# Reordering TensorE's slot in a tiled attention loop, and one quarter of V loaded earlier

## The edit

TensorE's slot s becomes: transposes of tile s-2, both score halves of tile s, the projection, the V product. The projection is written as two matmuls of 64 output partitions each, beside each other in the array, where it was one of 128. ScalarE takes the late half's exponential first, then the copy of the transposes, then the early half's exponential. SyncE loads the quarter of V that a head needs first (place 0) before it issues the exchange of the head's group 0; the other three stay behind.

```diff
+                    late=(not opens or s >= 2) and s <= TILES + 1,
...
                 next_q(b, h, 2)
+                load_v(b, h, 0)
                 exchange(b, h, 0)
                 load_wo(b, h, 0)
-                for place in range(GT):
+                for place in range(1, GT):
                     load_v(b, h, place)
...
             def transpose(s):
-                tile = s["tile"] - 1
+                tile = s["tile"] - 2
                 pe.wait_ge(late_exp, tile + 1)
                 wait_pos(pe, copied, tile)
                 if s["out"]:
                     wait_pos(pe, added, s["out"][0] * GT + s["out"][2])
...
-                                               prob[:, (s["s"] - 1) % 2, t * P:(t + 1) * P], keep["ident"][:, :])
+                                               prob[:, s["s"] % 2, t * P:(t + 1) * P], keep["ident"][:, :])
...
                 wait_pos(pe, added, n)
-                if s["turn"]:
-                    pe.wait_ge(copied, s["tile"])
-                nc.tensor.matmul(ps[:, TURN_BANK, 0:D], oT[:, g % 2, j * P:(j + 1) * P], wo[:, g // 2, :],
-                                 start=True, stop=True).then_inc(projected, 1)
+                if s["late"]:
+                    pe.wait_ge(copied, s["tile"] - 1)
+                for side in (0, DH):
+                    last = nc.tensor.matmul(ps[side:side + DH, TURN_BANK, 0:D],
+                                            oT[:, g % 2, j * P + side:j * P + side + DH], wo[:, g // 2, :],
+                                            start=True, stop=True)
+                last.then_inc(projected, 1)
 
             def body(b, h, s):
+                if s["late"]:
+                    transpose(s)
                 if s["scores"]:
                     score(s, 0)
-                if s["turn"]:
-                    transpose(s)
-                if s["scores"]:
                     score(s, 1)
...
             def body(b, h, s):
+                if s["scores"]:
+                    exponent(s, 1)
                 if s["turn"]:
                     take(s)
                 if s["scores"]:
-                    exponent(s, 1)
                     exponent(s, 0)
```

## What the kernel has to compute

```python
Q = einsum('btd,hkd->bthk', x, W_Q) + b_Q      # K and V in the same way
scores = einsum('bqhk,bshk->bhqs', Q, K) / sqrt(64)
attn = softmax(scores, axis=-1)
out_h = einsum('bhqs,bshk->bqhk', attn, V)
return einsum('bqhk,hdk->bqd', out_h, W_O) + b_O
```

## The kernel as it stood

| what | value |
|---|---|
| time, median of 3 | 3404.74 us (3401.21 to 3408.04) |
| profiled execution, its time / its span | 3403.59 us / 3402.1 us |
| PE, DVE, ACT busy over the span | 96%, 82%, 52% |
| from 1400 to 2000 us: PE, DVE busy; DMA share | 589.10, 566.05 us of 600; 0.94 |
| from 2600 to 3300 us: PE, DVE busy; DMA share | 697.08, 672.63 us of 700; 0.87 |
| PE instructions in these two stretches | 2614 in 600 us, 3115 in 700 us |
| one slot, first score matmul to first score matmul | 4.87 us (2016.40 to 2021.27) |
| the slot in which a group's first V product runs | 5.12 us (2006.41 to 2011.53) |
| mean granted clock | 0.988 of full speed |

### Profiler output for the unedited kernel

How to read it: one execution, slowest core, us unless ns; L and a number is a source line. 1 busy time by engine, 2 the same in 40 slices (tenths; PEclk the granted TensorE clock), 3 DMA queues, 4 the chain that set the end, 5 groups by cost and what they waited for, 6 DMA issues and landing times.

```text
span 3402.1 us, 51752 instructions
## 1 busy us (share of the span) xinstructions
PE 3279.5 (96%) x13443; PEld 1719.3 (51%) x13444; DVE 2775.1 (82%) x3431; ACT 1761.3 (52%) x3013; POOL 1118.7 (33%) x1347
## 2 busy tenths in 40 slices
PE   7799998997999999999999999999999999999998
PEld 3354444554555555555555555555555555555553
DVE  8613443336999999999999998999999999999996
ACT  4312410434555555556556565655666556666553
POOL 4677760114555555555545454440000000000000
PEclk9899999998999999999999999999999999999999
DMA  8614876666999999999999999998888888888886
GB/s 309 247 62 166 309 232 168 228 228 179 250 242 241 250 239 246 238 243 251 248 244 249 242 246 237 247 267 233 225 221 214 223 222 228 218 223 223 210 224 169
DMA packets 348743, 777.67 MB, mean 229 GB/s; under 512 B 130541, under 2 KB 182520, under 8 KB 340112
## 3 DMA queue, kind: packets, MB, share of 16 engines
q1 hardware_dynamic: 315664, 708.30, 76.5%
q0 software_dynamic: 33024, 68.71, 7.8%
HBM read 238.22 MB, written 161.61 MB: 118 GB/s over the span
## 4 chain that ended last, share of the span: by engine, by line
PE 63%; SPq 6%; DMA 3%; DVE 2%; issue 1%; ACT 0%; ACTq 0%; DVEq 0%
PE at_ps L1026 26%; PE at_ps L1056 24%; PE at_ps L1069 7%; SPq L918 6%; PE at_ps L1039 6%; DMA at_v<-v_rows 3%; DVE at_blocks L1147 1%; DVE at_half_max L1131 1%; ACT at_prob L1104 0%; SPq L909 0%; DMA at_moved<-at_blocks 0%; DVE at_acc_second L1173 0%; ACT at_turned_sb L1092 0%; DVE at_acc L1155 0%; DVE at_acc L1173 0%
## 5 line engine op out<-in xcount | busy, mean ns | idle before, releaser
L1104 ACT ACTIVATE at_prob<-at_ps,at_neg_max 128x1024 f32<-128x1024 f32 x1024 | 1132.5, 1111 | 917.6 <-DVE at_neg_max L1136 879.5
L1131 DVE TENSOR_REDUCE at_half_max<-at_ps 128x1 f32<-128x1024 f32 x1024 | 1241.3, 1214 | 100.5 <-PE at_ps L1026 37.7
L1026 PE MATMUL at_ps<-ahead_k_hl,ahead_q_hh 128*128 128x512 f32 x2048 | 909.6, 444 | 6.8 <-PEq L594 6.8
L1147 DVE STREAM_TRANSPOSE at_blocks<-at_prob 128x1536 f32<-128x1536 f32 x512 | 905.4, 1768 | 0.0
L1026 PE MATMUL at_ps<-ahead_k_hl,ahead_q_ll 128*128 128x512 f32 x2048 | 812.1, 397 | 0.0
L1056 PE MATMUL at_ps<-at_moved,at_v 128*64 128x512 f32 x3072 | 746.0, 606 | 4.1 <-DMA at_moved<-at_blocks 4.1
L1026 PEld LDWEIGHTS at_ps<-ahead_k_hl,ahead_q_hh 128*128 128x128 f32 x2048 | 387.5, 189 | 463.5 <-issue 415.3
L1026 PEld LDWEIGHTS at_ps<-ahead_k_hl,ahead_q_ll 128*128 128x128 f32 x2048 | 390.7, 191 | 46.8
L978 POOL TENSOR_SCALAR ahead_gu<-ahead_gu,at_g_gain 128x256 f32<-128x256 f32 x256 | 236.6, 924 | 431.5 <-DMA ahead_gu<-ye,at_g_index 391.9
L1092 ACT COPY at_turned_sb<-at_ps 128x512 f32<-128x512 f32 x512 | 302.4, 591 | 126.3 <-PE at_ps L1039 110.5
L1056 PEld LDWEIGHTS at_ps<-at_moved,at_v 128*64 128x64 f32 x3072 | 186.7, 136 | 351.8 <-issue 347.3
(11 more groups left out here) (119 smaller groups left out, 2283.3 us busy)
## 6 DMA issues: line engine op xcount, KB each, us to landing
at_moved<-at_blocks SPq DMA_DIRECT2D x2048, 192.0 KB
ahead_k_hl<-k_parts SPq DMA_DIRECT2D x64, 1024.0 KB, 7.9
ahead_q_hh<-q_parts SPq DMA_DIRECT2D x128, 256.0 KB, 5.9
ahead_q_ll<-q_parts SPq DMA_DIRECT2D x128, 256.0 KB, 6.2
xbuf<-pr_zeros SPq DMA_DIRECT2D x32, 512.0 KB, 5.0
q_parts<-pr_part_hi SPq DMA_DIRECT2D x64, 256.0 KB, 2.2
q_parts<-pr_part_lo SPq DMA_DIRECT2D x64, 256.0 KB, 2.4
k_parts<-pr_part_hi SPq DMA_DIRECT2D x64, 256.0 KB, 2.2
```

Source lines behind the costliest of these rows:

```text
L1026: last = nc.tensor.matmul(ps[:, bank, :], q[:, g % 2, j * P:(j + 1) * P], k_hl[:, side, c * CH:(c + 1) * CH], start=first, stop=not first)
L1104: nc.scalar.activation(prob[:, i % 2, half * 1024:(half + 1) * 1024], ps[:, banks[0]:banks[1], :].rearrange("p b c -> p (b c)"), ACT.Exp, ...
L1131: nc.vector.tensor_reduce(half_max[:, i % 2, half:half + 1], ps[:, banks[0]:banks[1], :], AX.XY, ALU.max).then_inc(max_step, 1)
L1147: nc.vector.transpose(blocks[:, parity, :, j, :, :].rearrange("p c t k -> p t c k"), prob[:, (s["s"] - 1) % 2, 0:MOVED * P].rearrange("p ( ...
```

## A guess before measuring

The prediction took TensorE to bound attention, VectorE only just behind, with a new 4.92 us loop through the shared bank. From 3404.7 us it took 35 us for V and 15 us for the slot: 3355 us, range 3305 to 3397 us.

## On the chip

New time over old: 0.9718, so faster.

The changed kernel takes 3309.9 us (median of 8, 3303.73 to 3317.05) against 3405.59 us (8 runs, 3401.21 to 3410.4): ratio 0.9718, 95% interval 0.9706 to 0.973. That is 96 us less, where 50 us were forecast.

The account below looks back on a forecast made before the run.

Parts of the forecast that it names:

- TensorE is the bound, VectorE just behind.: Attention: TensorE's 4.87 us slots run almost without gaps; VectorE has some 4.7 us of work a slot.
- V's load ahead of the exchange gains 35 us.: Wait for V's first quarter and half-speed V products behind it: about 40 us, less 5 us for the later exchange.
- The slot gains 0.03 us, 15 us in all, because a loop through the shared PSUM bank is 4.92 us long.: Attention slot: transposes wait until the last projection is added; loop 4.92 us, slot taken as 4.90 against 4.93 us.
- the transposes' weight loads: First term of the loop through the shared bank, 0.58 us, ahead of 0.78 us from first to last early-half matmul.
- the forecast's 0.44 us from the last score matmul to the maximum: Term of the loop through the shared bank: 0.44 us from the early half's last matmul until the maximum starts.
- TensorE's own work falls to perhaps 4.79 us, because the halved projection shares a mode with the V product.: Attention slot: TensorE's work falls from 4.87 to perhaps 4.79 us, as halved projection and V product share one array mode.
- The 0.25 us of every fourth slot goes.: Attention: the 0.25 us TensorE loses to the copy in every fourth slot disappears.
- The later exchange costs 5 us.: With V's load ahead, the exchange starts 0.6 us later; 5 us were left for that.
- the prediction's own alternative: Attention slot: if the shared-bank loop is shorter than read, TensorE's 4.79 us sets the slot; time nears 3300 us.

## Review

### Why the prediction came out right in direction and short in size

The forecast was 3355 us: 50 us less, 35 of them from V's earlier load and 15 from the slot. Measured were 3309.9 us, 96 us less, 5 us above the lower end of the stated range (3305 to 3397 us).

The main cause: TensorE's slot became shorter, on the mean of an undisturbed head from 4.95 to 4.81 us (a plain slot from 4.87 to 4.74 us; the head of 16 slots from 79.2 to 77.0 us, 70 us over 32 heads). The wait for V's first quarter, 31 us over the heads with what follows it, went as well; 18.5 us came back as waits for moved blocks in the profiled execution. By runs: with the V load left behind the exchange the changed kernel took 3355.5 us against 3402.7 us, 47 us less; the load on top of that brought it to 3309.9 us.

- **"TensorE is the bound, VectorE just behind."** Right for the kernel before. TensorE's records fill 597 of 600 us before and after, and VectorE's rose from 576.5 to 591.9 us, so that in the changed kernel the two end nearly together. The 3.4 us given from the second maximum to the next first one are 3.49 us in the rows (2019.01 to 2022.50).
- **"V's load ahead of the exchange gains 35 us."** The mechanism was right and the size depends on the rest: alone in the old kernel it took the time from 3402.7 to 3375.9 us, 27 us; in the new order it was worth 50 us, since there the late load made TensorE wait for V 44.9 us, in 31 waits, instead of 24.9 us in 17. The forecast priced it by the old slot. It also said that the V products run at half speed behind a long wait; behind the one it read, TensorE's granted clock was 0.50.
- **"The slot gains 0.03 us, 15 us in all, because a loop through the shared PSUM bank is 4.92 us long."** This step failed, and it is most of the miss. The loop exists (with half of the V products left out, the transposes waited for VectorE's accumulation in 488 slots), but it is 4.73 us long. The mis-sized term is the transposes' weight loads: forecast 0.58 us, measured 0.41 us to the first score matmul. In the old slot the first of the four loads began together with the last score matmul before them (2022.07), and the second came 0.23 us later; behind the V product, in the new slot, it comes 0.06 us later. So 0.17 us of the old row were the time of that score matmul, which the forecast's 0.44 us from the last score matmul to the maximum already held: they were counted twice. The signal from VectorE took 0.07 us, not 0.11 us; the stretch from the first maximum to the end of the accumulation 3.04 us, not 3.01 us. Against a mean slot of 4.93 us the forecast set 4.90 us; measured were 4.95 and 4.81 us.
- **"TensorE's own work falls to perhaps 4.79 us, because the halved projection shares a mode with the V product."** It fell further, to 4.74 us (with half of VectorE's accumulation left out, which shortens the loop, the slot stayed at 4.74 us), and not for that reason. With the projection whole again the changed kernel took 3307.6 us, the same. In the old order the halves alone did gain, 3402.7 to 3367.8 us. The forecast missed that in the old slot the projection's weights were loaded late, 0.11 us after ScalarE's copy of the transposes had ended and 0.20 us into the last score matmul. New order or halves each take that away, about 0.08 us a slot, and the second to do so finds nothing left. The other 0.05 us lies, by the rows, where the transposes left the middle of the scores: from slot start to last score matmul 2.17 us became 2.11 us. The Trainium skill, TensorEngine Tiling (Array Packing), Key Properties, says that a change of tiling mode drains TensorE. By that rule a halved projection only moves the drain, from between projection and V product to between scores and projection. The trace agrees: the halved projection's weights load 0.32 us after the last score matmul begins, where the whole one's load together with it; in return the V product's weights load while the halved projection runs, and behind the whole one they don't.
- **"The 0.25 us of every fourth slot goes."** Most of it did. The slot in which a group's first V product runs went from 5.12 us to 4.83 us in the heads that the program writes out (the first and the last of each batch) and in two of four places of the heads that run in a hardware loop, which is 0.09 us above the plain slot instead of 0.25 us. The 0.09 us left go with a later V product: its weights load at 2419.41 there, 0.07 us after ScalarE's copy of the last group's output has ended (2418.75 + 0.59 = 2419.34). The first slot of a looped head is 4.89 us, and the ninth 4.97 us. In the ninth, V's weights load 0.23 us after that copy (it ended at 2156.71, they load at 2156.94), so the copy alone does not explain it; what does stays open.
- **"The later exchange costs 5 us."** The sign was right, and the size was more than that in the profiled execution, where the fourteenth slots together were 18.5 us too long, with TensorE waiting for moved blocks. In three further kernels with both the new order and the early load they were 6.5, 14.3 and 4.4 us too long. With the V load alone and with the new order alone they were not at all (under 0.1 us); it takes both.

With the loop at its real length, the prediction's own alternative, TensorE's work setting the slot and a time near 3300 us, was the case that came. That the time lies so near to it is in part luck: TensorE's work was 4.74 us and not 4.79 us, the early load was worth 50 us and not 35 us, and against both stood the waits for moved blocks and the slots in which VectorE is late.

### What to carry to other kernels

A stretch of back-to-back records may not be added twice: where a weight load and a matmul start at the same time, the load's length is no term of its own, and the sum goes by starts alone. Two fixes for one delay don't add: before pricing a bundle, ask which parts take away the same wait, and price each transfer wait by the slot of the new schedule, not of the old. When three things (TensorE 4.74 us, the bank's loop 4.73 us, VectorE's nearly full queue) meet at one length, the next gain needs all three: half of the accumulation left out (0.35 us instead of 0.48 us) or half of the V products left out moved the head of 77.0 us only to 76.4 and 76.9 us.

### What was not expected

- Some slots are slower in a head that runs in a hardware loop than in the same head written out. In the changed kernel the second slot of a head is 5.03 us in loops and 4.74 us written out, the sixth 4.89 and 4.74 us. Before, the second was 4.95 to 4.97 against 4.87 us. It is not so in every order: in the kernel before with the projection in halves both are 4.79 us. Less work on VectorE brings 5.03 down to 4.88 us, so it passes through VectorE; what in the loop costs the rest was not tried.
- After a wait of some microseconds the V products ran slower, 3.06 us instead of 1.72 us behind the wait that ended at 2023.86, with a granted clock of 0.61 instead of 1.00.
- TensorE lost 100 us of work in a stretch of 600, and the mean slot went only from 4.81 to 4.80 us: a full engine is not by itself the only bound.
